# Layer 12 feed-forward: routing ahead of the shared part, and rows moved by indirect transfers

### Which function is being tuned?

```python
xn = xf * jax.lax.rsqrt(jnp.mean(xf * xf, axis=-1, keepdims=True) + eps)
probs = jax.nn.softmax(xn @ router_w.T, axis=-1)
topk_p, topk_i = jax.lax.top_k(probs, K)
rw = topk_p / jnp.sum(topk_p, axis=-1, keepdims=True)
...
xg = xf[dispatch]                               # [E, 320, h]: the first 320 tokens of each expert
gate = jax.nn.silu(jnp.einsum('ech,ehi->eci', xg, rg))
up = jnp.einsum('ech,ehi->eci', xg, ru)
eout = jnp.einsum('eci,eih->ech', gate * up, rd)
contrib = eout * (w * valid)[..., None]
routed = jnp.zeros_like(xf).at[dispatch.reshape(-1)].add(contrib.reshape(-1, h))
shared = jax.nn.silu(x @ sg) * (x @ su) @ sd
return shared + SCALE * routed.reshape(b, s, h)
```

### What was edited?

The norm and the routing move ahead of the shared feed-forward. `route_pairs` gives, for each token and each of its two experts, a weight and a position in one list of 8 x 320 rows in device memory. The shared part is cut into four parts of inner width 512, which run as two stages of two. Beside the first stage GpSimd scatters the normed rows to the list by 32 indirect transfers of 128 rows (1 KB a row); beside the second it gathers each token's two result rows back by another 32. Between the two stages `listed_experts` reads the rows of each expert from the list by plain transfers, turns them on TensorE, runs the feed-forward in float32 as before, and stores the result rows. `add_pairs` adds the gathered rows, weighted, to the residual stream at the end. The list is filled with zeros during the layer norm. The diff, cut:

```diff
@@ norm_transpose: new argument later, a list of loads
+                for dst, load, sem in later:
+                    sp.dma_start(dst, load).then_inc(sem, 16)
@@ experts: new arguments beside and ahead
+                for dst, load, sem in ahead:
+                    sp.dma_start(dst, load).then_inc(sem, 16)
...
+            if beside is not None:
+                @block.gpsimd
+                def _(pool):
+                    beside(pool)
@@ new: route_pairs (as route, but positions in one list of rows)
+def route_pairs(c, name, srcT, w, pair_wgt, place):
...
+                mask = both[:].rearrange("p t e -> p (t e)")
+                pe.matmul(cps[:, 0:P], mask, c.ones[:], start=True, stop=True).then_inc(s["counted"], 1)
+                pe.matmul(bps[:, 0:P], strict[:], mask, start=True, stop=False, skip_group_check=True)
+                pe.wait_ge(s["counts"], 1)
+                pe.matmul(bps[:, 0:P], counts[:], prefix[:, 0:P], start=False, stop=True, skip_group_check=True).then_inc(s["before"], 1)
...
+                before = bps[:, 0:P].rearrange("p (t e) -> p t e", e=E)
...
+                for i in range(2):
+                    dve.tensor_tensor(at[:, i], sel[:, i], both[:], ALU.mult)
+                dve.drain()
+                dve.tensor_reduce(place_f[:], at[:], AX.X, ALU.add)
+                dve.drain()
+                dve.tensor_copy(place[:], place_f[:])
@@ new
+def scatter_rows(pool, feat, place, rows_dram, scattered):
+    for t in range(NT):
+        for i in range(2):
+            pool.indirect_dma_start(out=rows_dram, out_offset=bass.IndirectOffsetOnAxis(ap=place[:, i, t:t + 1], axis=0),
+                                    in_=feat[:, t, :], in_offset=None, bounds_check=E * CAPACITY - 1,
+                                    oob_is_err=False).then_inc(scattered, 16)
+def gather_rows(pool, got, place, out_dram, gathered):
+    for t in range(NT):
+        for i in range(2):
+            pool.indirect_dma_start(out=got[:, i, t, :], out_offset=None, in_=out_dram,
+                                    in_offset=bass.IndirectOffsetOnAxis(ap=place[:, i, t:t + 1], axis=0),
+                                    bounds_check=E * CAPACITY - 1, oob_is_err=False).then_inc(gathered, 16)
@@ routed_experts, replaced by listed_experts
-def routed_experts(c, name, feat, wgt, slot, inner, w_gate, w_up, w_down, row_slots, part_slots, head_rows):
...
+def listed_experts(c, name, rows_dram, out_dram, inner, w_gate, w_up, w_down, w1, w2, w_in):
...
+                def rows(e):
+                    if e >= 2:
+                        sp.wait_ge(s["turned"], e - 1)
+                    sp.dma_start(xg[:, e % 2, 0:SC - 1, :], rows_dram[e * C:e * C + (SC - 1) * P, :]
+                                 .rearrange("(k p) d -> p k d", p=P)).then_inc(xg_in[e % 2], 16)
+                    sp.dma_start(xg[0:CW[-1], e % 2, SC - 1, :], rows_dram[e * C + (SC - 1) * P:(e + 1) * C, :]).then_inc(xg_in[e % 2], 16)
+                rows(0)
+                rows(1)
                 for e in range(E):
+                    sp.wait_ge(s["y"], e + 1)
+                    if e + 2 < E:
+                        load_weights(sp, [(w1[:, e % 2, 0], w_gate[e + 2].rearrange("(k p) m -> p k m", p=P)),
+                                          (w1[:, e % 2, 1], w_up[e + 2].rearrange("(k p) m -> p k m", p=P)),
+                                          (w2[:, e % 2], w_down[e + 2].rearrange("(k p) m -> p k m", p=P))], w_in[e % 2])
+                        rows(e + 2)
+                    sp.dma_start(out_dram[e * C:e * C + (SC - 1) * P, :].rearrange("(k p) d -> p k d", p=P),
+                                 y[:, e % 2, 0:SC - 1, :]).then_inc(y_out[e % 2], 16)
+                    sp.dma_start(out_dram[e * C + (SC - 1) * P:(e + 1) * C, :], y[0:CW[-1], e % 2, SC - 1, :]).then_inc(y_out[e % 2], 16)
                 for j in range(2):
+                    sp.wait_ge(y_out[j], 32 * (E // 2))
             @block.tensor
             def _(pe):
+                def turn(e):
+                    pe.wait_ge(xg_in[e % 2], 32 * (e // 2 + 1))
+                    if e >= 1:
+                        pe.wait_ge(s["xgT"], e)
+                    for k in range(KC):
+                        for r in range(SC):
+                            last = pe.transpose(ps[:, k, r * P:r * P + CW[r]], xg[0:CW[r], e % 2, r, k * P:(k + 1) * P],
+                                                c.ident[0:CW[r], 0:CW[r]])
+                    last.then_inc(s["turned"], 1)
+                def up(e, m):
+                    q = e * MI + m
+                    if q >= 2:
+                        pe.wait_ge(s["h"], q - 1)
+                    for g in range(2):
+                        for k in range(KC):
+                            last = pe.matmul(ps[:, UP + 2 * (m % 2) + g, 0:C], w1[:, e % 2, g, k, m * P:(m + 1) * P], xgT[:, e % 2, k, :],
+                                             start=(k == 0), stop=(k == KC - 1))
+                    last.then_inc(s["up"], 1)
+                def down(e):
+                    pe.wait_ge(s["h"], (e + 1) * MI)
+                    if e >= 1:
+                        pe.wait_ge(s["y"], e)
+                    for r in range(SC):
                         for m in range(MI):
+                            last = pe.matmul(ps[0:CW[r], DOWN + r // 2, (r % 2) * D:(r % 2 + 1) * D], hT[:, e % 2, m, r * P:r * P + CW[r]],
+                                             w2[:, e % 2, m, :], start=(m == 0), stop=(m == MI - 1))
+                    last.then_inc(s["down"], 1)
+                turn(0)
+                for e in range(E):
+                    pe.wait_ge(w_in[e % 2], 48 * (e // 2 + 1))
+                    pe.wait_ge(s["xgT"], e + 1)
+                    for m in range(MI):
+                        up(e, m)
+                    if e + 1 < E:
+                        turn(e + 1)
+                    down(e)
...
+def add_pairs(c, name, got, pair_wgt, gathered):
+    with Stage(c.nc, name) as st:
+        with c.nc.Block() as block:
+            @block.vector
+            def _(dve):
+                dve.wait_ge(gathered, 16 * 2 * NT)
+                for i in range(2):
+                    for t in range(NT):
+                        dve.scalar_tensor_tensor(out=c.x[:, t, :], in0=got[:, i, t, :], scalar=pair_wgt[:, i, t, :], in1=c.x[:, t, :],
+                                                 op0=ALU.mult, op1=ALU.add)
+                    dve.drain()
@@ l3_ffn
-    ctx, (wgt, slot, one, feat) = tile_ctx(c, [("l3f_wgt", [P, NT, E], F32), ("l3f_slot", [P, NT, E + 2], F32),
-                                               ("l3f_one", [P, NT, 2], F32), ("l3f_feat", [P, NT, D], F32)])
-    with ctx:
+    inner = d["l3f_g"].shape[2]
+    ctx, (one, zero, feat, pair_wgt, place, got) = tile_ctx(c, [
+        ("l3f_one", [P, NT, 2], F32), ("l3f_zero", [P, 1, D], F32), ("l3f_feat", [P, NT, D], F32), ("l3f_pair", [P, 2, NT, 1], F32),
+        ("l3f_place", [P, 2, NT], I32), ("l3f_got", [P, 2, NT, D], F32)])
+    rows_dram, out_dram = (nc.dram_tensor(f"l3f_{n}", (E * CAPACITY, D), F32, kind="Internal").ap() for n in ("rows", "out"))
+    with ctx, Stage(nc, "l3f") as st:
+        cleared, scattered, gathered = st.sem("cleared"), st.sem("scattered"), st.sem("gathered")
+        w_in = [st.sem(f"w_in{j}") for j in range(2)]
         fill(c, "l3f_ones", one[:], 1.0)
-        norm_transpose(c, "l3f_ln", c.x, dst_tok=feat, dst_T=c.xT)
-
-        experts(c, "l3f_s", c.xT, one, 2, d["l3f_sg"].shape[2], d["l3f_su"], d["l3f_sd"], gate=d["l3f_sg"])
+        fill(c, "l3f_z", zero[:], 0.0)
+        norm_transpose(c, "l3f_ln", c.x, dst_tok=feat, dst_T=c.xT, later=[
+            (rows_dram.rearrange("(t p) d -> p t d", p=P), zero[:].broadcast_to([P, E * CAPACITY // P, D]), cleared)])
         with nc.sbuf_tensor("l3f_rT", [P, KC, N], F32) as rT:
             norm_transpose(c, "l3f_rms", feat, dst_T=rT, eps=float(np.finfo(np.float32).eps), rms=True)
-            route(c, "l3f_route", rT, d["l3f_r"], wgt, top=2, slot=slot)
-        routed_experts(c, "l3f_e", feat, wgt, slot, d["l3f_g"].shape[2], d["l3f_g"], d["l3f_u"], d["l3f_d"],
-                       d["l3f_rows"], d["l3f_cols"], d["l3f_heads"])
+            route_pairs(c, "l3f_route", rT, d["l3f_r"], pair_wgt, place)
+        def scatter(pool):
+            pool.memset(got[:], 0.0)
+            pool.wait_ge(cleared, 16)
+            scatter_rows(pool, feat, place, rows_dram, scattered)
+            pool.wait_ge(scattered, 16 * 2 * NT)
+        def gather(pool):
+            gather_rows(pool, got, place, out_dram, gathered)
+        with nc.sbuf_tensor("l3f_w1", [P, 2, 2, KC, inner], F32) as w1, nc.sbuf_tensor("l3f_w2", [P, 2, inner // P, D], F32) as w2:
+            first = []
+            for e in range(2):
+                first += [(w1[:, e, 0], d["l3f_g"][e].rearrange("(k p) m -> p k m", p=P), w_in[e]),
+                          (w1[:, e, 1], d["l3f_u"][e].rearrange("(k p) m -> p k m", p=P), w_in[e]),
```

(225 more changed lines are left out.)

54 lines of the change are left out of this document (removed).

### Where does the old version spend its time?

The page is one execution under the profiler, slowest core; times in us unless marked ns, Lnnn a source line. Parts: engine busy times, 40 slices in busy tenths (PEclk is TensorE's granted clock), DMA queues, the critical chain, the costliest instruction groups (busy, mean ns, idle before and its releaser), DMA issues. The chain is left out here.

```text
span 6841.5 us, 74365 instructions
## 1 busy us (share of the span) xinstructions
PE 5531.7 (81%) x25918; PEld 3420.0 (50%) x25918; DVE 3683.1 (54%) x6306; ACT 2061.7 (30%) x3342; POOL 776.9 (11%) x636
## 2 busy tenths in 40 slices
PE   7996779998762777689687877878788988897999
PEld 3333225664540323466466666666652337454665
DVE  5874881123357488655456555555538845214443
ACT  2775871115212200222212222222125742111000
POOL 3220000001010144012111111111110000001000
PEclk9998999999965999789799999999899986898998
DMA  3210000000000000000000000000012200101110
GB/s 86 39 29 7 1 0 25 18 25 3 7 12 17 17 13 2 8 34 0 8 4 5 5 5 5 5 5 2 16 26 61 40 11 1 40 0 56 38 55 12
DMA packets 98049, 126.58 MB, mean 19 GB/s; under 512 B 13768, under 2 KB 78416, under 8 KB 97496
## 3 DMA queue, kind: packets, MB, share of 16 engines
q1 hardware_dynamic: 97752, 122.63, 6.6%
HBM read 107.52 MB, written 14.68 MB: 18 GB/s over the span
## 5 line engine op out<-in xcount | busy, mean ns | idle before, releaser
L1097 PE MATMUL l0x_rho<-l0x_z,l0x_sel 128*77 128x512 f32 x616 | 302.8, 615 | 75.1 <-DVE l0x_z L1061 65.3
L704 DVE TENSOR_REDUCE l3x_s_negmax<-l3x_s_ps 128x1 f32<-128x512 f32 x512 | 318.9, 683 | 49.5 <-PE l3x_s_ps L509 49.5
L704 DVE TENSOR_REDUCE l0a_negmax<-l0a_ps 128x1 f32<-128x512 f32 x512 | 316.2, 683 | 42.2 <-PE l0a_ps L509 42.2
L1032 ACT ACTIVATE l0x_h<-l0x_feT,l0x_txb 128x1024 f32 x308 | 328.7, 1137 | 23.3 <-DVE l0x_z L1061 23.3
L660 ACT ACTIVATE l3x_s_pt<-l3x_s_ps 128x512 f32<-128x512 f32 x512 | 268.5, 603 | 100.2 <-PE l3x_s_ps L536 100.1
L2635 PE MATMUL l3a_p_ps<-l3a_wsb,xT 128*128 128x512 f32 x512 | 242.4, 638 | 47.8 <-issue 39.7
L1389 DVE SCALAR_TENSOR_TENSOR x_res<-l0f_e_ps,l0f_wgt,x_res 128x256 f32<-128x256 f32 x128 | 61.9, 484 | 389.0 <-PE l0f_e_ps L1349 389.0
L1337 PE MATMUL l0f_e_ps<-xT,l0f_e_w 128*128 128x512 f32 x512 | 226.6, 597 | 10.8 <-DMA l0f_e_b<-in_l0f_b 10.8
L1337 PE MATMUL l3f_s_ps<-xT,l3f_s_w 128*128 128x512 f32 x512 | 222.4, 595 | 12.5 <-DMA l3f_s_w<-in_l3f_sd 12.5
L1097 PEld LDWEIGHTS l0x_rho<-l0x_z,l0x_sel 128*77 128x77 f32 x616 | 79.7, 148 | 297.0 <-DVE l0x_z L1061 206.5
L660 ACT ACTIVATE l0a_pt<-l0a_ps 128x512 f32<-128x512 f32 x384 | 202.2, 624 | 82.2 <-PE l0a_ps L536 82.2
(11 more groups left out here) (775 smaller groups left out, 11823.9 us busy)
## 6 DMA issues: line engine op xcount, KB each, us to landing
l0f_e_w<-in_l0f_W SPq DMA_DIRECT2D x16, 512.0 KB, 4.4
l3f_e_w<-in_l3f_g SPq DMA_DIRECT2D x8, 1024.0 KB, 5.0
l3f_e_w<-in_l3f_u SPq DMA_DIRECT2D x8, 1024.0 KB, 7.2
l3f_e_w<-in_l3f_d SPq DMA_DIRECT2D x8, 1024.0 KB, 9.6
l0a_stack<-l0a_parts SPq DMA_DIRECT2D x112, 64.0 KB, 3.5
l0a_stack<-l0a_parts SPq DMA_DIRECT2D x56, 128.0 KB, 4.3
l3x_s_stack<-l3x_s_parts SPq DMA_DIRECT2D x112, 64.0 KB, 4.8
l3x_s_stack<-l3x_s_parts SPq DMA_DIRECT2D x56, 128.0 KB, 5.0
```

Of the source, the lines that this page charges most:

```text
L704: dve.tensor_reduce(negmax[:, p % 2, t, hd, kh:kh + 1], ps[:, TOP + i % 3, :], AX.X, ALU.max, negate=True).then_inc(s["mx"], 1)
L1032: last = act.activation(h[:, t % 2, k, :], feT[:, k, bass.ds(bi * S, S)], ACT.Tanh, bias=txb[:, k, bass.ds(bi * S2 + t, 1)])
L1097: last = pe.matmul(rho[0:S2, hf, :], sel[:, S2 - 1 - t:2 * S2 - 1 - t], z[:, t % 2, hf * 512:(hf + 1) * 512], start=(t == 0), stop=(t == S ...
```

### What were the times without the change?

| what | value |
|---|---|
| time, median of 3 runs (lowest to highest) | 6837.79 us (6835.76 to 6841.78) |
| the profiled execution, its own time | 6843.22 us |
| span of its trace | 6841.5 us |
| TensorE busy | 5531.7 us, 81% of the span |
| VectorE, ScalarE, GpSimd busy | 54%, 30%, 11% |
| transfers | 126.58 MB, 19 GB/s on average |
| idle of TensorE before the first matmul of the shared part (`experts`, line 1337), waiting for weights | 12.5 us |
| window from 6285 to 6832 us | TensorE busy 525.58 of 547 us, granted clock 0.95 |

### What was expected?

The prediction took TensorE to set the time where the change acts: 327 us saved in the routed stage less 30 us given back is 297 us, about 6541 us, stated as 6545 us, with a range of 6515 to 6615 us.

### Did it help?

Faster: a run takes 4.5% less time than it did.

The kernel after takes 6528.83 us (median of 4 runs, 6527.29 to 6530.58) against 6836.77 us for the kernel before (4 runs, 6823.90 to 6841.78): a ratio of 0.9552, 95% interval 0.9536 to 0.9569, 308 us less. The profiled execution took 6527.29 us, its span is 6525.6 us.

What follows compares the result with a forecast made beforehand.

Steps and rivals of the forecast that it cites:

- TensorE sets the time, and the change takes the moving of rows off it: Routed stage, 577 us: TensorE busy nearly throughout; gathering, spreading and scattering by 0/1 matrices leave it, 327 us less.
- What stays: New expert stage: 227 us kept, 9 us for 48 added transposes, 14 us for landing, copy and last store; about 250 us.
- The indirect transfers are the open price: GpSimd beside the shared halves: 5.2 us room per transfer; hidden at 3 us, above 5.2 each further microsecond costs 64 us.
- The way to end slower: Transfers of 10.5 us each, gathers and scatters both sticking out: 6884 us; slower by over 0.2% had chance 0.05.
- A second filling of the shared part: Shared part cut into two halves: its pipeline fills a second time, put at 10 us given back.
- additions at the end: End of the sublayer: 32 weighted additions at 0.44 us each, 14 us given back.
- Three more stage borders: Borders between the new stages: three more, about 6 us given back.
- the routing keeps its length: Routing, moved ahead of the shared part: its length stays unchanged.
- the 297 us of the sum: Whole kernel: 327 us saved in the expert stage less 30 us given back, ending about 6541 us.

### Why was the prediction right?

The kernel came out at 6528.83 us, 308 us below the 6836.77 us of before; 6545 us was forecast, with a range of 6515 to 6615 us. The cause is that rows are no longer moved by TensorE: the expert stage, which carried the 0/1 matmuls, fell from 578.8 to 247.9 us, and the transfers in their place are hidden.

- *TensorE sets the time, and the change takes the moving of rows off it.* Right. With the old gather, spread and scatter matmuls put back into the new kernel as dead work on zeros, the expert stage grew from 247.9 to 531.6 us: 284 of the 331 us were TensorE's time on them. The other 47 us belonged to what hung on them. From the traces, not from an experiment: the old stage left TensorE idle for 37.4 us where the stage with the dead matmuls leaves 6.9, waiting above all for VectorE to split rows into bf16 parts (16.2 us for the result rows, 14.6 us at the start for the normed rows and the first 0/1 matrix), and its matmuls ran at a granted clock of 0.94 against 0.99. The prediction took the stage's length minus what stays, and so did not need that split; adding the busy times of the removed groups, 332 us, would have overstated the matmuls' part by 48 us.
- *What stays: 227 us of matmuls, 9 us of transposes, 14 us of entry and exit, 250 us in all.* Right: 229.5 us of matmuls, 11.6 us of transposes, 5.7 us from the stage's first instruction to its first expert matmul (the first transposes among them), 5.3 us from its last matmul to the next stage, and 247.9 us in all. Rows and weights of the next expert arrived in time, and its transposes covered the wait for the last product: TensorE was busy 179.66 of the 180 us from 6120 to 6300 us.
- *The indirect transfers are the open price, hidden below 5.2 us each, likely 3.* Right on the side, wide on the size: 1.3 us each. With each set done three times, 96 transfers beside each half, the last sublayer took 684.8 us against 685.2; taken out from beside the shared part into stages of their own, they cost 96 us more. The way to end slower, 10.5 us for each, was eight times too dear. No row of the kernel before could show it, so the 3 us were a guess; that the transfers fell on the hidden side rests on the width of the room, 5.2 us for each, and in part on luck.
- *A second filling of the shared part, 10 us; additions at the end, 14 us.* Right: 9.8 us and 14.2 us. The 14 us came from a row; the 10 us were put without a working.
- *Three more stage borders, 6 us; the routing keeps its length.* Too much: the added fill cost 1.6 us, the other borders are already inside the stage lengths above, and the routing took 2.3 us less. With the expert stage, 330.9 us shorter instead of 327, that makes the 297 us of the sum into 307.5.
- *The order by itself* stood in no term, rightly: in the kernel before, routing first and the shared part cut in two around the routed stage changed the last sublayer from 993.7 to 995.7 us.

### What carries over to other kernels?

Gathering and scattering rows by 0/1 matmuls charges the engine that sets the time for work without arithmetic; ask which engine or queue is idle in a neighbouring stage that does not depend on the result, and reorder so that the moving stands beside it. The order alone was worth nothing here and the transfers would have cost about 96 us in the open; the two together brought 308 us. Size such a change by the stage's length minus what stays: the busy times of the removed groups added up to 332 us here, through overlap and a lower clock, and removing their matmuls was worth 284.

### What did the runs show of the hardware?

An indirect transfer of 128 rows of 1 KB kept GpSimd about 1.0 us and followed the last one after 1.28 us (scatter) or 1.30 us (gather); its data landed 2.6 us after issue in the median. The Trainium skill, in "DMA: Bandwidth & Descriptors", section "Anatomy of one DMA — SWDGE (gpsimd) path", fits about 2.0 us plus the bytes over 436 GB/s for one transfer from GpSimd, mostly waiting for the write to be confirmed. For 128 KB that is 2.3 us as an estimate by this fit of the Trainium skill; the trace's 2.6 us agrees, and its 1.3 us pitch shows that the waits of neighbouring transfers overlap. The Trainium skill, in "Perfetto Trace Analysis", section "DMA Instruction — SWDGE (GPSIMD)", says that the profile's end of such an instruction is the end of descriptor generation and not of the movement; the trace agrees, 1.0 us against 2.6.

A pause of TensorE showed in its clock. In the old expert stage each of four waits of about 4.1 us for VectorE was followed by matmuls at a granted clock of 0.50 to 0.61; at 0.50, 36 of them took 8.6 us, against 4.8 us at 1.00 without a wait ahead. The stage with the dead matmuls, whose only long wait is one of 5.2 us at its start, ran at 0.99 on average.

The cross-attention of the eighth and eleventh sublayers, unchanged, ran at different granted clocks in the two traces. The windows of the kernel before, in the eighth and the eleventh:

```profile
2880.00:2940.00 60.00, 56.56 (x373) 49.16 (x372) 46.69 (x80) 21.12 (x26) 0.00 (x0) 0.89 0.00 1
...
5680.00:5720.00 40.00, 39.30 (x179) 35.23 (x178) 22.16 (x38) 9.75 (x12) 0.00 (x0) 0.59 0.00 1
```

and of the kernel after:

```profile
2878.00:2938.00 60.00, 57.90 (x278) 51.52 (x278) 35.83 (x61) 16.24 (x20) 0.00 (x0) 0.64 0.00 1
...
5675.00:5715.00 40.00, 38.49 (x252) 32.93 (x251) 31.12 (x54) 14.12 (x18) 0.00 (x0) 0.88 0.00 1
```

TensorE is busy over 94% of all four windows, yet the clock is 0.89 and 0.88 in two of them and 0.64 and 0.59 in the others, a mix of 2.4 and 1.2 GHz that leans either way (the same score matmul takes 422 ns at the least and 883 at the most), and fewer matmuls pass at the lower one. From the first to the last score matmul the eighth sublayer took 139.5 us before and 176.7 after, the eleventh 181.8 and 137.9; in the four kernels of the experiments they took 176.7 to 181.9 and 141.0 to 180.2. So about 37 us were lost in one and 44 won in the other in this pair of traces, which nearly cancels; two such places can explain a spread like the 6822.57 to 6884.38 us of the kernel before beside the experiments. What tips the clock there was not tried.
